# List ends ahead of the dispatch, the high expert's weights on ScalarE, the folded weights ahead of the first transposes

## The chip, the cores and the metric

The kernel runs on one core of a Trainium2 chip. The metric is the time of one execution on the device in microseconds (us). Three runs of the kernel before gave 411.24, 411.60 and 411.89 us, median 411.6 us. The profile is of one further execution, which took 410.59 us; its profiled span is 408.9 us. Five engines work side by side, each in its own program order, and meet by semaphores: TensorE (PE), VectorE (DVE), ScalarE (ACT), GpSimd (POOL) and SyncE (SP), which issues DMAs.

## What is computed

`x` is 32 x 256 tokens of 128 features: 8192 tokens, 64 tiles of 128. The reference, cut to what matters:

```python
xn = layernorm(x)
# attention branch: two paths joined by Wo
h    = silu(concat(xn[n], xn[n-w]) @ Wm1 + bm1) @ Wm2 + bm2    # w = 1..4, mean over w
attn = softmax(top8(causal(q @ k.T / sqrt(D))))                # q, k, v = xn @ Wq, Wk, Wv + biases
a    = concat(h.mean, attn @ v) @ Wo + bo
# expert branch: 8 experts, each token goes to its best 2
probs = softmax(xn @ Wg); two best, their weights normalised
f    = sum over the 2 of weight * (relu(xn @ W1[e] + b1[e]) @ W2[e] + b2[e])
out  = x + a + f
```

## The kernel before

The work comes in four stages.

**Setup and gates (0 to about 71 us).** SP loads `x` in 16 groups of four tiles (`load(g)`), then weights. TensorE transposes four weights (L556) and multiplies them into folded ones (L693 to L700): `wqk`, `wvo`, `wloc`, `bsum`, and three columns for the gate and the query. Eight batches of eight tiles run through: VectorE statistics (`statistics`, L920, `moments`, L927), GpSimd `normal` (L424 to L431, reciprocal root and shift), ScalarE `layernorm` (L783, writes `rows`), TensorE `turn` (transposes, L565), ScalarE copy to `xT` (L855), TensorE `logits` (L573), VectorE `best` (two best experts, L941 to L949), GpSimd `choose` (L470 to L489, code of the expert pair), VectorE `onehot` (L934), TensorE `ranks` (L582 to L587), VectorE `places` (L956 to L962). The batches overlap: turn t of the loop does `normal(t)` and `choose(t-2)` on GpSimd.

**Attention (about 71 to 243 us).** 16 groups of two sequences. VectorE does the top-8 search (L1069 to L1095), the neighbour sums (L1103), the chosen weights (L1110), the results (L1117) and the pair sums (L1123) of each group. After the first groups VectorE computes where the list of each expert pair begins (`list_starts`, `begin`, L981 to L986), then for a batch at a time the slot of each token (`list_slots`, L993 to L1000). GpSimd waits for each batch of slots and sends its rows to the sorted list in DRAM by indirect DMAs, 64 in all (L521). Behind them in GpSimd's program stand the list ends (`after`, 28 one-column writes, L526 to L533) and the zeroing of the 16 groups of `xT`, which becomes the accumulator `extra` (L539; each zeroing waits for TensorE's last use of that group). In step `a == 13` VectorE makes four small diagonals from `ident` (`diagonals`, L1029) and compares list positions with `begin` and `after` (`extra_masks`, L1059 to L1063).

**Extra units (about 243 to 270 us).** 27 units (`n < NX`), the tails of lists that share a tile, each with one expert. SP fetches rows of the sorted list, TensorE transposes (L663), multiplies by the first expert matrix (L679) and the second (L766), ScalarE copies (L868) and applies relu (L878), VectorE adds into `extra` (L1236, L1244).

**Walk over the 64 tiles (about 270 us to the end).** 64 units of two experts each, `low` and `high`. For each unit VectorE copies both experts' first matrices (256 columns and 2 of bias) from `w1` into one of four buffers `wcur` (`weights`, L1205; `wcur` lies over the buffer `u`, so the trace names it `u`), three units ahead of the unit whose result it finishes in the same turn. TensorE takes L663, 4 products L673 and 4 products L766 for a unit; ScalarE one copy L868 and 4 relus L878; VectorE L1236, L1219, L1252, L1259. GpSimd adds the finished tile to `out` by an indirect DMA (L547), behind a one-column write (L546) that waits for `y`. Expert numbers are read from `expert_of` into registers of VectorE and TensorE every eight units (L1274, L754).

What sets the order around the change is the order in which each engine's program is written, nothing else.

## Time and profile before

| | us |
|---|---|
| median of 3 runs (411.24 to 411.89) | 411.6 |
| profiled execution, its own time | 410.59 |
| span of its profile | 408.9 |
| TensorE busy | 361.1 (88%) |
| VectorE busy | 317.5 (78%) |
| ScalarE busy | 285.7 (70%) |
| GpSimd busy | 235.7 (58%) |
| end of the last GpSimd DMA issue on the chain | 402.3 |

Read the busy shares stage by stage. In a stage in which each engine waits now and then, the one that waits least, or whose wait ends last, sets the pace. The granted TensorE clock stands in a column of its own: 1.00 is 2.4 GHz, 0.50 is 1.2 GHz, and a value between is a stretch that holds both.

### The profile page before, as it was taken

The numbers are of one execution on the slowest core, as the hardware profiler recorded it, in microseconds if no ns is written. First come the engines' busy times: TensorE is split into PE (matmuls) and PEld (weight loads), VectorE is DVE, ScalarE is ACT, GpSimd is POOL, SyncE is SP. The second block draws the span as 40 slices with busy tenths as digits, with TensorE's granted clock in tenths as the row PEclk, the third lists the DMA queues.
The fourth block names the chain that finished last, engine by engine and source line by source line (L and its number), as shares of the span: only waits on it lengthen the run. The fifth ranks groups of instructions, "written<-read, shape, count | busy, mean of one in ns | idle before, by whom it ended". The sixth has DMA issues, their size and how long they took to land. (4 is left out here: it accounts for less than half of the span.)

```text
span 408.9 us, 9987 instructions
## 1 busy us (share of the span) xinstructions
PE 361.1 (88%) x2697; PEld 325.4 (80%) x2697; DVE 317.5 (78%) x1337; ACT 285.7 (70%) x729; POOL 235.7 (58%) x416
## 2 busy tenths in 40 slices
PE   1699999799999999999949799989999999999990
PEld 0689896577777777778728789989999999999990
DVE  2469976899999899999997826567888878888782
ACT  3676671888999988989938837766666666666660
POOL 4846866000277777777950000008888888888884
PEclk9955655999999999999978989999999999999996
DMA  5991000000122222222103222223445555554432
GB/s 147 270 265 48 2 1 2 0 1 27 34 81 72 73 73 86 88 84 72 54 1 79 55 60 63 60 53 48 67 67 69 65 68 74 66 73 65 56 35 26
DMA packets 48790, 26.85 MB, mean 66 GB/s; under 512 B 7136, under 2 KB 47584, under 8 KB 48736
## 3 DMA queue, kind: packets, MB, share of 16 engines
q1 hardware_dynamic: 37472, 17.73, 16.7%
q0 software_dynamic: 11264, 8.50, 14.8%
q8 instruction: 23, 0.38, 0.4%
q14 instruction: 31, 0.25, 0.2%
HBM read 13.52 MB, written 12.68 MB: 64 GB/s over the span
## 5 line engine op out<-in xcount | busy, mean ns | idle before, releaser
L547 POOL DMA_INDIRECT out<-y,xg x64 | 100.4, 1568 | 18.6 <-POOL idle L546 18.6
L878 ACT ACTIVATE hid<-ps,u 128x128 f32<-128x128 f32 x256 | 73.0, 368 | 44.2 <-PE ps L673 44.2
L766 PE MATMUL ps<-w,hid 128*128 (+1 forms) x620 | 85.2, 277 | 3.0 <-ACT hid L878 1.8
L521 POOL DMA_INDIRECT sorted_rows<-rows,slot x64 | 68.4, 1069 | 21.7 <-issue 19.8
L766 PEld LDWEIGHTS ps<-w,hid 128*128 128x128 f32 x620 | 76.5, 192 | 4.8 <-issue 3.4
L673 PE MATMUL ps<-xgT,u 128*128 128x128 f32 x512 | 69.3, 278 | 2.4 <-ACT hid L878 1.2
L673 PEld LDWEIGHTS ps<-xgT,u 128*128 128x128 f32 x512 | 62.1, 191 | 5.1 <-issue 2.7
L1236 DVE TENSOR_TENSOR z<-ps,b2rep 128x128 f32<-128x128 f32 x155 | 39.0, 286 | 30.6 <-PE ps L766 24.6
L546 POOL MEMSET idle<- 128x1 f32 x64 | 21.1, 329 | 49.3 <-DVE y L1259 49.3
L1205 DVE COPY u<-w 128x258 f32 x128 | 45.7, 357 | 0.1
L1103 DVE TENSOR_TENSOR u<-ps,bsb 128x512 f32<-128x512 f32 x64 | 39.7, 684 | 4.7 <-PE ps L597 3.5
L822 ACT ACTIVATE u<-u 128x2048 f32<-128x2048 f32 x16 | 30.6, 1913 | 3.2 <-DVE u L1103 2.9
L656 PE MATMUL ps<-wloc,pairs 128*128 128x128 f32 x256 | 32.0, 279 | 0.0
L656 PEld LDWEIGHTS ps<-wloc,pairs 128*128 128x128 f32 x256 | 30.7, 196 | 0.0
L868 ACT COPY xgT<-ps 128x128 f32<-128x128 f32 x91 | 25.0, 275 | 7.6 <-PE ps L663 7.4
L573 PE MATMUL ps<-wgate,xT 128*128 128x9 f32 x128 | 26.4, 345 | 2.8 <-ACT xT L855 2.8
L573 PEld LDWEIGHTS ps<-wgate,xT 128*128 128x128 f32 x128 | 25.8, 308 | 3.3 <-issue 2.2
L783 ACT ACTIVATE rows<-x,shift,rstd 128x128 f32<-128x128 f32 x64 | 25.5, 489 | 3.4 <-POOL shift L431 3.4
L626 PE MATMUL ps<-xT,q 128*128 128x128 f32 x64 | 14.8, 315 | 13.3 <-ACT e L815 13.3
L1123 DVE TENSOR_TENSOR pairs<-u 128x1024 f32<-128x1024 f32 x16 | 19.6, 1228 | 8.7 <-ACT u L822 8.5
L663 PE MATMUL ps<-ident,xg 128*128 128x128 f32 x91 | 24.6, 273 | 0.0
L626 PEld LDWEIGHTS ps<-xT,q 128*128 128x128 f32 x64 | 10.1, 198 | 16.9 <-issue 16.7
(188 smaller groups left out, 806.8 us busy)
## 6 DMA issues: line engine op xcount, KB each, us to landing
xg<-sorted_rows SPq DMA_DIRECT2D x91, 65.5 KB, 2.0
x<-in_L_attn_mu SPq DMA_DIRECT2D x16, 256.0 KB, 5.2
out<-x SPq DMA_DIRECT2D x16, 256.0 KB
w<-in_L_ffn_W SPq DMA_DIRECT2D x1, 1024.0 KB, 7.3
w<-in_L_ffn_W SPq DMA_DIRECT2D x2, 512.0 KB, 7.4
sorted_rows<-rows,slot POOLq DMA_INDIRECT x64, 2.4
out<-y,xg POOLq DMA_INDIRECT x64, 3.4
b2rep<-in_L_ffn_b SPq DMA_DIRECT2D x1, 512.0 KB, 5.2
```

What stands on the lines that cost most here:

```text
L521: pool.indirect_dma_start(sorted_rows, bass.IndirectOffsetOnAxis(ap=slot[:, j:j + 1], axis=0), rows[:, j, :], None).then_inc(sent, 16)
L547: pool.indirect_dma_start(out_rows, bass.IndirectOffsetOnAxis(ap=xg[:, n % XB, TOK:TOK + 1].bitcast(U32), axis=0), y[:, m % YB, :], None, ...
L573: last = pe.matmul(psG[b % 2][:, j * 16:j * 16 + E + 1], xT[:, b * TB + j, :], wgate[:, :], start=True, stop=True)
L656: last = pe.matmul(psLO[:, j * P:(j + 1) * P], pairs[:, g % 2, w, j * P:(j + 1) * P], wloc[:, :], start=(w == 0 and j == 0), stop=False, s ...
L673: last = pe.matmul(psH[n % 2][:, m * P:(m + 1) * P], wcur[:, n % WB, i, c * P:(c + 1) * P], xgT[:, n % 2, :], start=True, stop=True)
L766: last = pe.matmul(psY[n % 2][:, i * D:(i + 1) * D], hid[:, n % 2, i * HC + c, :], w, start=(c == 0), stop=(c == HC - 1))
L783: last = nc.scalar.activation(rows[:, b * TB + j, 0:D], x[:, b * TB + j, :], ACT.Identity, scale=rstd[:, b % 2, j:j + 1], bias=shift[:, b ...
L822: nc.scalar.activation(u4, u4, ACT.Silu).then_inc(silu_ready, 1)
L878: last = nc.scalar.activation(hid[:, n % 2, m, :], psH[n % 2][:, m * P:(m + 1) * P], ACT.Relu, bias=bias)
L1103: last = dve.tensor_tensor(u4[:, w, :, :], pa, bsb[:, g % 2, :, W - 1 - w:W - 1 - w + N], ALU.add)
L1205: last = dve.tensor_copy(wcur[:, n % WB, i, :], w1[:, bass.ds(ex, 1), :].rearrange("p a w -> p (a w)"))
L1236: last = dve.tensor_tensor(z[:, n % 2, i, :], psY[n % 2][:, i * D:(i + 1) * D], b, ALU.add)
```

## The change

Three things are changed, with the semaphores that they need.

1. GpSimd writes `after` ahead of the dispatch, as soon as `begin` is there, and no longer behind it.
2. In the walk ScalarE copies the high expert's matrix (`high_weights`), three units ahead of its own relus, and VectorE only the low one (`low_weights`). ScalarE loads the high experts' numbers into registers every eight units. TensorE waits for both copies.
3. ScalarE's queue issues the six loads that the fold needs (`wo`, four bias columns, `wgate`), ahead of ScalarE's first work; SP no longer does, so that its loads of `x` groups 2 and on stand six places earlier. TensorE does the eight fold products ahead of the first `turn`. ScalarE copies the three gate columns (`gate_setup_done`) where all seven copies stood, and the four large results behind the copies of the first `xT` (`setup_done`); TensorE waits for the first ahead of `logits(0)` and for the second ahead of `ranks(0)`.

```diff
--- before.py
+++ after.py
@@ -351,10 +353,6 @@
             load(1)
             for dst, src in ((wq, Wq), (wk, Wk), (wv, Wv), (wm2, Wm2)):
                 sp.dma_start(dst[:, :], src).then_inc(tload, 16)
-            sp.dma_start(wo[:, :, :], Wo.rearrange("(a p) d -> p a d", p=P)).then_inc(wload, 16)
-            for n, src in ((0, bq), (1, bk), (2, bv), (4, bm2)):
-                sp.dma_start(bcol[:, n:n + 1], src.rearrange("(p a) -> p a", a=1)).then_inc(wload, 16)
-            sp.dma_start(wgate[:, 0:E], Wg).then_inc(wload, 16)
             load(2)
             load(3)
             sp.dma_start(bcol[:, 3:4], bm1.rearrange("(p a) -> p a", a=1)).then_inc(mload, 16)
@@ -471,7 +469,7 @@
                 wait(pool, gd_ready, b)
                 pool.tensor_tensor(gdiff[:, :], gtop[:, b % 2, :, 0], gtop[:, b % 2, :, 1], ALU.subtract)
                 if b == 0:
-                    pool.wait_ge(setup_done, 1)
+                    pool.wait_ge(gate_setup_done, 1)
                 pool.tensor_scalar(cb[:, at], lg[:, b % 2, :, E], SCALE, qkb[:, :], ALU.mult,
                                    ALU.add).then_inc(gif_ready, 1)
                 pool.wait_ge(gif_ready, b + 1)
@@ -511,16 +509,6 @@
             choose(NB - 1)
             gates(NB - 1)
 
-            pool.wait_ge(gate_ready, NB)
...
             pool.wait_ge(begin_ready, 1)
             pool.memset(after[:, 0:1], 0.0)
@@ -532,6 +520,16 @@
                 else:
                     last = pool.tensor_copy(after[:, p:p + 1], begin[:, r:r + 1])
             last.then_inc(after_ready, 1)
+
+            pool.wait_ge(gate_ready, NB)
+            pool.wait_ge(tok_ready, 1)
+            pool.wait_ge(xn_ready, 2 * NB)
+            for b in range(NB):
+                pool.wait_ge(slot_ready, b + 1)
+                link(pool.memset(idle[:, :], 0.0))
+                for j in range(b * TB, (b + 1) * TB):
+                    pool.indirect_dma_start(sorted_rows, bass.IndirectOffsetOnAxis(ap=slot[:, j:j + 1], axis=0),
+                                            rows[:, j, :], None).then_inc(sent, 16)
 
             for g in range(NG):
                 pool.wait_ge(v_psum, g + 1)
@@ -667,6 +665,7 @@
                 wait(pe, hid_ready, n - 1)
                 if main(n):
                     pe.wait_ge(wcur_ready, n - NX + 1)
+                    pe.wait_ge(wcur_high_ready, n - NX + 1)
                     for i in range(2):
                         for c in range(HC):
                             m = i * HC + c
@@ -680,27 +679,30 @@
                                          xgT[:, n % 2, :], start=True, stop=True)
                 last.then_inc(hid_psum, 1)
 
+            pe.wait_ge(wT_ready, 1)
+            pe.wait_ge(brep_ready, 1)
+            pe.wait_ge(wload, 16 * N_WLOAD)
+            pe.matmul(ps[6][:, 0:D], wT[:, 0, :], wT[:, 1, :], start=True, stop=True)
...
+            pe.matmul(ps[5][:, 4:5], brep[:, 0, :], bcol[:, 1:2], start=True,
+                      stop=True).then_inc(fold_psum, 1)
+
             for t in range(NB):
+                if t == 3:
+                    pe.wait_ge(setup_done, 1)
+                    pe.wait_ge(place_const_ready, 1)
                 if batch(t - 3):
                     ranks(t - 3)
+                if t == 1:
+                    pe.wait_ge(gate_setup_done, 1)
                 if batch(t - 1):
                     logits(t - 1)
                 turn(t)
-                if t == 0:
-                    pe.wait_ge(wT_ready, 1)
-                    pe.wait_ge(brep_ready, 1)
-                    pe.wait_ge(wload, 16 * N_WLOAD)
...
-                    pe.wait_ge(setup_done, 1)
-                    pe.wait_ge(place_const_ready, 1)
             ranks(NB - 3)
             logits(NB - 1)
             pe.wait_ge(walk_const_ready, 1)
@@ -769,6 +771,10 @@
 
         @block.scalar
         def _(act):
+            for n, src in ((0, bq), (1, bk), (2, bv), (4, bm2)):
+                nc.scalar.dma_start(bcol[:, n:n + 1], src.rearrange("(p a) -> p a", a=1)).then_inc(wload, 16)
+            nc.scalar.dma_start(wo[:, :, :], Wo.rearrange("(a p) d -> p a d", p=P)).then_inc(wload, 16)
+            nc.scalar.dma_start(wgate[:, 0:E], Wg).then_inc(wload, 16)
             act.wait_ge(wload, 16 * N_WLOAD)
             act.wait_ge(const_ready, 1)
             for n, col in enumerate((0, 2, 4)):
@@ -845,11 +851,7 @@
                     act.wait_ge(fold_psum, 1)
                     nc.scalar.copy(wgate[:, E:E + 1], ps[5][:, 2:3])
                     nc.scalar.copy(qbias[:, :], ps[5][:, 0:1])
-                    nc.scalar.mul(qkb[:, :], ps[5][:, 4:5], SCALE)
-                    nc.scalar.copy(wqk[:, :], ps[6][:, 0:D])
-                    nc.scalar.copy(wvo[:, :], ps[6][:, D:2 * D])
-                    nc.scalar.mul(wloc[:, :], ps[6][:, 2 * D:3 * D], 1.0 / W)
-                    nc.scalar.copy(bsum[:, :], ps[6][:, 3 * D:4 * D]).then_inc(setup_done, 1)
+                    nc.scalar.mul(qkb[:, :], ps[5][:, 4:5], SCALE).then_inc(gate_setup_done, 1)
                 for h in range(2):
                     act.wait_ge(xT_psum, 2 * t + h + 1)
                     nc.scalar.copy(xT[:, t * TB + h * TG:t * TB + (h + 1) * TG, :],
@@ -857,6 +859,11 @@
                                    ).then_inc(xT_ready, 1)
                 if batch(t - 2):
                     signed(t - 2)
+                if t == 0:
+                    nc.scalar.copy(wqk[:, :], ps[6][:, 0:D])
+                    nc.scalar.copy(wvo[:, :], ps[6][:, D:2 * D])
+                    nc.scalar.mul(wloc[:, :], ps[6][:, 2 * D:3 * D], 1.0 / W)
+                    nc.scalar.copy(bsum[:, :], ps[6][:, 3 * D:4 * D]).then_inc(setup_done, 1)
                 if t == 1:
                     act.wait_ge(mload, 16 * N_MLOAD)
                     for b in range(2):
@@ -904,10 +911,29 @@
                     values(a)
                 turned_weights(a - 1)
 
+            def high_weights(n, ex):
+                m = n - NX
+                wait(act, hid_psum, NX + m - WB + 1 if m >= WB else 0)
+                wait(act, hid_ready, NX + m - WB + 1 if m >= WB else 0)
+                nc.scalar.copy(wcur[:, n % WB, 1, :], w1[:, bass.ds(ex, 1), :].rearrange("p a w -> p (a w)")
+                               ).then_inc(wcur_high_ready, 1)
+
+            act.wait_ge(pairs_ready, NG)
+            act.wait_ge(table_ready, 1)
+            act.wait_ge(eload, 16 * N_ELOAD)
+            highs = []
             for n in range(1, NU):
                 if n + 1 < NU:
                     turned_rows(n + 1)
                 hidden(n)
+                ahead_n = n + WB - 1
+                m = ahead_n - NX
+                if ahead_n < NU and main(ahead_n):
+                    if m % RM == 0:
+                        highs = nc.values_load_multi_w_load_instructions(
+                            expert_of[0:1, 1, m:m + RM], engines=(mybir.EngineType.Activation,), min_val=0,
+                            max_val=E - 1, skip_runtime_bounds_check_because="the walk names the E experts only")[1]
+                    high_weights(ahead_n, highs[m % RM])
 
         @block.vector
         def _(dve):
@@ -1197,15 +1223,12 @@
             dve.wait_ge(table_ready, 1)
             dve.wait_ge(xtable_ready, 1)
 
-            def weights(n, i, ex):
+            def low_weights(n, ex):
                 m = n - NX
-                if i == 0:
-                    wait(dve, hid_psum, NX + m - WB + 1 if m >= WB else 0)
-                    wait(dve, hid_ready, NX + m - WB + 1 if m >= WB else 0)
-                last = dve.tensor_copy(wcur[:, n % WB, i, :],
-                                       w1[:, bass.ds(ex, 1), :].rearrange("p a w -> p (a w)"))
-                if i == 1:
-                    last.then_inc(wcur_ready, 1)
+                wait(dve, hid_psum, NX + m - WB + 1 if m >= WB else 0)
+                wait(dve, hid_ready, NX + m - WB + 1 if m >= WB else 0)
+                dve.tensor_copy(wcur[:, n % WB, 0, :],
+                                w1[:, bass.ds(ex, 1), :].rearrange("p a w -> p (a w)")).then_inc(wcur_ready, 1)
 
             def gate(n):
 
@@ -1281,14 +1304,12 @@
                     biased(d, ex_of.get(d))
                     gate(d)
                 if n < NU and main(n):
-                    weights(n, 0, ex_of[n][0])
+                    low_weights(n, ex_of[n][0])
                 if d >= 0:
                     if main(d):
                         half(d)
                     else:
                         keep(d, tile_at[d])
-                if n < NU and main(n):
-                    weights(n, 1, ex_of[n][1])
                 if d >= 0 and main(d):
                     whole(d)
```

TensorE's order at the start of the program, before (L556 are the weight transposes, L565 the transposes of the first normalised rows, L693 to L700 the fold, L573 the gate logits of batch 0):

```order
1 L556 MATMUL ps<-ident,wq 128x128 [waits tload,const_ready]
5 L565 MATMUL ps<-ident,rows 128x128 [waits xn_ready]
7 L565 MATMUL ps<-ident,rows 128x128 [waits xn_ready]
9 L693 MATMUL ps<-wT 128x128 [waits wload,brep_ready,wT_ready]
16 L700 MATMUL ps<-bcol,brep 128x1
17 L573 MATMUL ps<-wgate,xT 128x9 [waits xT_ready,place_const_ready,setup_done]
```

The same place after the change (line numbers of the changed kernel: L563 is the transposes of rows, L685 to L692 the fold, L571 the logits):

```order
1 L554 MATMUL ps<-ident,wq 128x128 [waits tload,const_ready]
5 L685 MATMUL ps<-wT 128x128 [waits wload,brep_ready,wT_ready]
12 L692 MATMUL ps<-bcol,brep 128x1
13 L563 MATMUL ps<-ident,rows 128x128 [waits xn_ready]
15 L563 MATMUL ps<-ident,rows 128x128 [waits xn_ready]
17 L571 MATMUL ps<-wgate,xT 128x9 [waits xT_ready,gate_setup_done]
```

The fold has moved from between the first transposes and the first logits to ahead of both.

GpSimd's order around the dispatch, before (`idle` and `sorted_rows` alternate eight times, of which the last stands here):

```order
170 L519 MEMSET idle 128x1
171 L521 DMA sorted_rows<-rows,slot 8192x131 x8
185 L521 DMA sorted_rows<-rows,slot 8192x131 x8
186 L526 MEMSET after 128x1
187 L533 COPY after<-begin 128x1 x25
188 L531 MEMSET after 128x1 x2
189 L539 MEMSET xT 128x512 x16
```

And after the change:

```order
170 L514 MEMSET after 128x1
171 L521 COPY after<-begin 128x1 x25
172 L519 MEMSET after 128x1 x2
173 L529 MEMSET idle 128x1
174 L531 DMA sorted_rows<-rows,slot 8192x131 x8
```

The 28 writes of `after` have moved ahead of all 64 dispatch DMAs; the zeroing of `xT` now follows the last DMA directly.

ScalarE's order where the walk begins, after the change (`u<-w` is the copy of the high matrix; `hid<-ps,w` are relus of extra units, `hid<-ps,u` of the walk; before, only the rows of `xgT` and `hid` stand there):

```order
300 L933 TENSOR_LOAD expert_of
302 L918 COPY u<-w 128x258
303 L875 COPY xgT<-ps 128x128
304 L885 ACTIVATE hid<-ps,w 128x128 x2
310 L918 COPY u<-w 128x258
311 L875 COPY xgT<-ps 128x128
312 L885 ACTIVATE hid<-ps,u 128x128 x4
314 L918 COPY u<-w 128x258
```

The copy stands between a unit's relus and the next copy of transposed rows.

## Rows read from the trace of the kernel before

**Rows 1.** Windows: length; busy PE, PEld, DVE, ACT, POOL; granted clock; DMA share, GB/s

```profile
0.00:71.50 71.50, 56.20 (x332) 50.96 (x333) 46.22 (x365) 40.90 (x107) 45.36 (x170) 0.67 0.39 105
71.50:203.00 131.50, 122.05 (x854) 100.02 (x853) 119.35 (x367) 116.96 (x185) 74.63 (x102) 1.00 0.19 58
276.20:404.30 128.10, 121.57 (x1046) 117.78 (x1044) 103.06 (x435) 80.09 (x306) 107.86 (x128) 0.99 0.48 62
```

**Rows 2.** Timeline, 0 to 22 us: start, length, engine, operation [idle before, releaser]

```profile
8.13 0.98 ACT L775 ACTIVATE brep<-ones,bcol 128x128 f32<-128x128 f32 x3 [5.38 <-DMA wgate<-in_L_ffn_Wg]
9.49 3.19 ACT L783 ACTIVATE rows<-x,shift,rstd 128x128 f32<-128x128 f32 x8
...
16.62 0.16 ACT L846 COPY wgate<-ps 128x1 f32<-128x1 f32 x1 [3.94 <-PE ps L700]
...
18.36 3.23 ACT L783 ACTIVATE rows<-x,shift,rstd 128x128 f32<-128x128 f32 x8
...
18.71 2.97 PE L573 MATMUL ps<-wgate,xT 128*128 128x9 f32 x16 [2.13 <-ACT xT L855]
```

**Rows 3.** Timeline, GpSimd, 17 to 54 us

```profile
19.89 0.20 POOL L431 TENSOR_TENSOR shift<-shift,rstd 128x8 f32<-128x8 f32 x1
23.93 0.20 POOL L470 CAST gif<-gidx 128x16 f32<-128x16 uint32 x1 [3.84 <-DVE gidx L949]
...
47.27 0.20 POOL L424 TENSOR_TENSOR rstd<-mv,power 128x8 f32<-128x8 f32 x1 [0.90 <-DVE mv L927]
...
53.57 0.20 POOL L424 TENSOR_TENSOR rstd<-mv,power 128x8 f32<-128x8 f32 x1 [0.90 <-DVE mv L927]
```

**Rows 4.** Timeline, around the dispatch: VectorE's `begin` and first slots, then GpSimd

```profile
96.61 0.19 DVE L986 TENSOR_TENSOR begin<-ends,base 128x28 f32<-128x28 f32 x1
106.97 0.10 POOL L519 MEMSET idle<- 128x1 f32 x1 [35.09 <-DVE slot L1000]
...
198.10 4.92 POOL L533 COPY after<-begin 128x1 f32<-128x1 f32 x25
203.02 6.73 POOL L539 MEMSET xT<- 128x512 f32 x14
```

**Rows 5.** VectorE's diagonals: by source line, then in the timeline, and what follows

```profile
L1029 DVE TENSOR_SCALAR diag<-ident,tile_of x4: 596/5618/5809, 202.9 to 208.7; 128x64 f32<-128x64 f32 x4
209.46 1.15 DVE L1069 MAX8 top<-ps 128x8 f32<-128x128 f32 x4
218.26 1.15 DVE L1069 MAX8 top<-ps 128x8 f32<-128x128 f32 x4
229.17 1.15 DVE L1069 MAX8 top<-ps 128x8 f32<-128x128 f32 x4
210.00:214.00 4.00, 0.00 (x0) 0.02 (x1) 3.87 (x19) 3.05 (x9) 0.00 (x0) 0.56 0.00 0
```

**Rows 6.** Timeline, where the walk begins

```profile
270.55 1.13 PE L673 MATMUL ps<-xgT,u 128*128 128x128 f32 x8 [1.12 <-DVE u L1205]
276.93 1.61 POOL L547 DMA_INDIRECT out<-y,xg  x1 [0.60 <-POOL idle L546]
```

**Rows 7.** Timeline, the walk's end

```profile
400.76 1.55 POOL L547 DMA_INDIRECT out<-y,xg  x1 [0.28 <-POOL idle L546]
402.71 1.55 POOL L547 DMA_INDIRECT out<-y,xg  x1 [0.28 <-POOL idle L546]
```

**Rows 8.** Groups and source lines of the walk's copies, relus and register loads

```profile
L868 ACT COPY xgT<-ps 128x128 f32<-128x128 f32 x91 | 25.0, 275 | 7.6 <-PE ps L663 7.4
L878 ACT ACTIVATE hid<-ps,u 128x128 f32<-128x128 f32 x256 | 73.0, 368 | 44.2 <-PE ps L673 44.2
L806 ACT ACTIVATE bsb<-ps,bcol 128x512 f32<-128x512 f32 x16 | 10.8, 672 | 1.1 <-PE ps L595 1.0
L1205 DVE COPY u<-w x128: 279/296/630, 269.6 to 395.3; 128x258 f32 x128
L1274 DVEq TENSOR_LOAD <-expert_of x16: 594/597/612, 267.9 to 380.1; - x16
```

More of the change, by code:

```diff
@@ L217, in program @@
         fold_psum = sem("fold_psum")
+        gate_setup_done = sem("gate_setup_done")
         setup_done = sem("setup_done")
@@ L296, in program @@
         wcur_ready = sem("wcur_ready")
+        wcur_high_ready = sem("wcur_high_ready")
         hid_psum = sem("hid_psum")
@@ L512, in _ @@
             gates(NB - 1)
-            pool.wait_ge(gate_ready, NB)
-            pool.wait_ge(tok_ready, 1)
-            pool.wait_ge(xn_ready, 2 * NB)
-            for b in range(NB):
-                pool.wait_ge(slot_ready, b + 1)
-                link(pool.memset(idle[:, :], 0.0))
-                for j in range(b * TB, (b + 1) * TB):
-                    pool.indirect_dma_start(sorted_rows, bass.IndirectOffsetOnAxis(ap=slot[:, j:j + 1], axis=0),
-                                            rows[:, j, :], None).then_inc(sent, 16)
             pool.wait_ge(begin_ready, 1)
```

15 lines of the change are left out of this document (6 added, 9 removed).

## The prediction

> **What bounds the kernel now.** I read the windows by stage first, then the timeline of each stage and the waits in it, and last the chain of work that ended last. The first 71.5 us show no engine full: TensorE 56.2 us of them, at a mean clock of 0.67, VectorE 46.2, GpSimd 45.4 [rows 1]. The batches form a loop through all engines. In its steady part GpSimd starts `normal` every 6.30 us (47.27, 53.57) and each time waits 0.9 us for VectorE's moments, which stand behind a one-hot that waits for GpSimd's own `choose` [rows 3]. So the loop's rate is not TensorE's and I expect no batch to get faster. What counts is when the loop starts: ScalarE's first normalised rows wait until 9.49 us because its `brep` waited 5.38 us for the last load of the fold, `wgate` [rows 2]; the second batch's rows start at 18.36, the first logits at 18.71; and GpSimd's first `choose` stood idle 3.84 us for the best experts of batch 0 [rows 2, 3].
>
> From 71.5 to 203 us VectorE is the bound, 119.35 of 131.5 us [rows 1], so any shift of the setup is passed on whole, to the dispatch too, whose start hangs on VectorE's slots (GpSimd idle 35.09 us until 106.97, [rows 4]). Then comes one hole. VectorE's four diagonals of 64 columns need 0.6 us each at most (the shortest took 596 ns), but two of them took 5.6 to 5.8 us by the source-line view [rows 5]. They lie from 202.9 on, beside the 14 zeroings of `xT` on GpSimd, 203.02 to 209.75 [rows 4]. The durations overlap, so the real loss is one block of 5.7 us, from 203.02 to the start of the last at 208.7. Behind it TensorE has nothing at all in 210 to 214 us and the clock is a mean of 0.56 there [rows 5].
>
> In the walk TensorE has 121.6, GpSimd 107.9, VectorE 103.1 and ScalarE 80.1 of 128.1 us [rows 1]. Busy shares mislead here: GpSimd's issue of 1.55 us and the 0.4 us around it, with its one-column write, repeat every 1.95 us (400.76, 402.71; [rows 7]). From the first issue, 276.93, to the last, 402.71, there are 63 steps in 125.78 us [rows 6, 7], that is 1.997 each. The walk is bound by GpSimd, with 125.78 - 63 x 1.95 = 2.93 us in which it came late. Its end is its first `y` plus 63 steps.
>
> **The change, part by part.**
>
> *List ends.* 28 tiny writes take 4.92 us [rows 4]. They move to behind `begin` (96.61 + 0.19), so from 96.9 to about 101.9, in GpSimd's idle stretch that lasts to 106.97 [rows 4]: cost nothing, with 5 us to spare. If that cover were gone they would delay the dispatch by what is missing, at most 4.9. The dispatch keeps its start and its end (198.1 on the old clock), and the 14 zeroings follow at once: 13 of the groups have been free since TensorE finished group 12, and the 14th by the time its turn comes, since at 203.02 all 14 ran without a gap [rows 4]. At 6.73 / 14 = 0.48 each [rows 4] they end near 204.8. VectorE arrives at 202.9 as before. It was let go after the twelfth write (12 x 0.48 = 5.7 after 203.02), which is 203.8 in the new order; at worst it waits for all, 204.8. Before it was 208.7. Gain 4.0 to 4.9 us; I take 4.5.
>
> The Trainium skill, page "SBUF — State Buffer", section "Who interferes with whom", says that VectorE's two-port operations (copy, tensor_scalar between SBUF tensors) and GpSimd take one shared port pair as an exclusive lock, for one instruction. By that sentence alone the loser would wait for one zeroing, 0.5 us, and moving them would give nothing; that is the third rival below. The row with its 5.6 us speaks against it: the lock lasted through a run of twelve.
>
> *TensorE's clock behind the hole.* From the best scores at 218.26 to the next at 229.17 VectorE took 10.9 us; the step from 209.46 to 218.26 took 8.8 [rows 5], and about 0.5 us of table reading (an estimate, two short operations) belongs to the longer one. So 10.9 - 9.3 = 1.6 us went into waits on slow or late products. With 2 us of idle where 6 were, I expect full clock, and take these 1.6 (0 to 1.6).
>
> *Setup.* Six loads leave SP's queue and stand at ScalarE's head, where nothing else is due before `brep`. They are issued while SP issues the first of `x` and the four other weights, so `brep` can't run later than its 8.13 us; I guess 6 to 7. VectorE's and GpSimd's first statistics don't change. ScalarE then no longer has `brep` and the copy `wT` between it and the first rows, which start when the shift is there, near 8.9, not at 9.49 [rows 2]: 0.6 gained. TensorE does the fold from about 8, beside ScalarE's 3.2 us of rows. So ScalarE's wait of 3.94 us for the fold [rows 2] goes too, and two short waits for the transposes, which TensorE does right behind the rows, come back (0.4). The four large copies leave the path ahead of the logits (0.6, an estimate from four copies by the 275 ns kind, half overlapped, [rows 8]). That is 0.6 + 3.94 - 0.4 + 0.6 = 4.7: logits near 14.0 instead of 18.71. The second batch's rows come right behind the copies, near 14.8 instead of 18.36, and their inputs are in time, six SP issues earlier than before. Next is GpSimd's first `choose`. The best experts come 4.7 earlier, at 19.2, and GpSimd has just ended `normal(2)` (19.89 + 0.20, [rows 3]), perhaps 0.2 earlier than before. Its idle 3.84 us is gone and its own list is next: that caps the gain at 3.84 + 0.2 = 4.0. Everything from `normal(3)` on moves by this. The other end is 0, if what GpSimd's row waited for comes from somewhere I don't see. I take 4.0, since each step of it has a row.
>
> The Trainium skill, "DMA: Bandwidth & Descriptors", section "Issuing engines are not separate DMA queues", says that a second issuing engine saves only issue time. That is all I count; should the six loads hold back `x` groups 0 and 1, the shift would be later by the same amount.
>
> *The weight copies.* VectorE drops one copy of 296 ns in each of 64 units, ScalarE gains one. The trace has no ScalarE copy of 258 columns from SBUF: the nearest rows are 275 ns (128 columns from PSUM) and 672 ns (512 with a bias) [rows 8]. I take 0.40, between them by columns. ScalarE idles 44.2 / 64 = 0.69 us per unit on TensorE [rows 8], so that a unit of 2.00 costs it 1.31. 0.40, and a register load every eight units (597 ns on VectorE, [rows 8], so 0.07), fit into 0.69. At 0.67 it would be 0.74 and ScalarE would be the bound. Whoever waits on this copy has three units' time, so its place behind the relus is no wait for TensorE.
>
> At the walk's start TensorE waited 1.12 us for VectorE's pair of copies [rows 6]. The second copy and the extra unit's addition ahead of it drop out of that wait, 0.5 us as an estimate of twice the copy's 296 ns [rows 8]. But ScalarE's register load (0.6) and copy (0.4) three units earlier push relus of extra units by up to 0.5 us: I count 0.4 of gain (0 to 0.6). In the walk VectorE's `y` comes about 0.25 us earlier, and one of two port takers is gone (up to 630 ns when it collided, [rows 8]); GpSimd's 2.93 us of lateness should shrink by a third: 1.0 (-1.0 to 2.9). The floor of 63 x 1.95 = 122.9 us stays.
>
> **Sum.** 4.0 + 4.5 + 1.6 + 0.4 + 1.0 = 11.5 us. 410.59 - 11.5 = 399.1 for the profiled execution, whose span of 408.9 leaves 1.7 outside. It lay 1.0 below the median of 411.6, so the median comes to 400.1 us.
>
> **Rivals.**
> 1. *The setup gives little.* The loop has several entries, and GpSimd's list may set more of them than I see, or the half clock (0.67 mean) may make TensorE the bound of the early batches. If the loop starts only 1 us earlier, 4.0 becomes 1.0: 403.1. For it: GpSimd writes its constants between the first three `normal`, which no part of the change touches. Against: the 3.84 us of idle in the same list.
> 2. *ScalarE becomes the bound of the walk, and the kernel slower.* Place: between the relus of a unit and the relus of the next. A unit is 1.31 us + copy + 0.07; if the copy costs 0.67 and two hand-overs to and from TensorE (0.1 to 0.2 each) come to lie in the cycle, it is 2.25 us, 64 x 0.30 = 19 us more, and 400.1 + 1.0 + 19 = 420. It eats the whole gain from a unit of 1.95 + 11.5 / 64 = 2.13 us on. At 2.0 us, copy slow but no hand-overs, it costs 3 to 4: 404. Against: the nearest rows put the copy at 0.40.
> 3. *The hole stays.* If VectorE waits for one write only and the 5.7 us have another cause, or if the earlier zeroings catch another two-port operation of the same length, 4.5 and 1.6 fall out: 406.2. Against: VectorE's other operations from 198 to 203 read or write PSUM or are sums of two tensors, and the sums beside GpSimd's `after` copies ran at their usual length.
>
> **How the numbers follow.** Forecast 0.62; rival 1 0.14; rival 3 0.12; rival 2 mild (404) 0.08, rival 2 in full 0.03; nothing measurable 0.01. This kernel's measurement tells 0.2%, 0.8 us, from no change. The first four are faster: 0.96; same 0.01; slower 0.03. The likeliest's own range is 397.5 to 402.5 from its bounds (setup 3.4 to 4.6, hole 4.0 to 4.9, clock 0 to 1.6, walk and start 0 to 3.5). The range goes up to 406 to take in rivals 1 and mild 2 and most of 3: 396.8 to 406.
>
> **What would show it.** In the profile after: first logits near 14 us and the GpSimd's first cast of expert indices near 20 instead of 23.93, without its 3.84 us of idle; attention's first sums at 67.5 instead of 71.5. The `after` copies before the first dispatch DMA; the diagonals' longest under 2 us; ScalarE without its long wait on VectorE there, and full clock behind it. ScalarE's copies near 0.40 us, with waits on TensorE in the walk still there, 0.2 to 0.3 us each; GpSimd's first issue near 266.5 and its steps at 1.95. It is wrong if steps in the walk exceed 2.0 us, if the diagonals still take 5 us, or if the first `choose` waits again.

## The result, and the profile after

The median after the change is 408.2 us (9 runs, 407.45 to 409.6); before it is 411.46 us in the same session (9 runs). The ratio is 0.9946, 95% interval 0.9926 to 0.9965, so the kernel is faster by 0.5%, about 2.2 us (by the two medians 3.3 us; the differences below go by the ratios unless it is said otherwise). The forecast was 400.1 us with a range of 396.8 to 406: the sign is right, the size is not, and the time lies outside the range, nearest to the rival "the hole stays" (406.2).

"The hole" is the stretch in which VectorE stands in one operation, held up beside GpSimd's zeroings. The profiled execution took 409.6 us, its span 407.8 (before: 410.59 and 408.9). First the windows, columns as in [rows 1]; the first and the last are those of [rows 1], the second is the stretch behind the new hole, the third covers 3 us near attention's end:

```profile
0.00:71.50 71.50, 59.76 (x353) 54.16 (x354) 48.37 (x369) 42.47 (x107) 45.69 (x172) 0.79 0.39 105
203.00:209.50 6.50, 6.27 (x34) 6.05 (x35) 5.87 (x17) 4.11 (x5) 0.53 (x1) 0.59 0.14 42
236.00:239.00 3.00, 3.00 (x16) 3.00 (x16) 0.00 (x0) 0.00 (x0) 0.00 (x0) 0.50 0.19 54
276.20:404.30 128.10, 118.37 (x1036) 116.13 (x1034) 90.35 (x371) 96.56 (x361) 108.64 (x127) 0.98 0.50 62
```

There is again a stretch of low clock around 205 us, as before the change behind its hole [rows 5]. The timeline says why. First GpSimd, then VectorE:

```profile
104.32 0.10 POOL L529 MEMSET idle<- 128x1 f32 x1 [6.69 <-DVE slot L1026]
105.21 1.27 POOL L531 DMA_INDIRECT sorted_rows<-rows,slot  x1 [0.79 <-POOL idle L529]
...
191.22 0.96 POOL L531 DMA_INDIRECT sorted_rows<-rows,slot  x1 [0.30 <-issue]
192.18 6.11 POOL L537 MEMSET xT<- 128x512 f32 x13
...
191.40 0.15 DVE L1049 TENSOR_SCALAR tile_of<-tile_of 128x1 f32<-128x1 f32 x1
191.47 6.85 DVE L1076 TENSOR_SCALAR xtilef<-xtilef 128x28 f32<-128x28 f32 x1
198.68 1.15 DVE L1095 MAX8 top<-ps 128x8 f32<-128x128 f32 x4
207.48 0.73 DVE L1055 TENSOR_SCALAR diag<-ident,tile_of 128x64 f32<-128x64 f32 x4
208.55 1.15 DVE L1095 MAX8 top<-ps 128x8 f32<-128x128 f32 x4
219.23 1.15 DVE L1095 MAX8 top<-ps 128x8 f32<-128x128 f32 x4
228.41 1.15 DVE L1095 MAX8 top<-ps 128x8 f32<-128x128 f32 x4
```

The four diagonals, of which the longest took 5.8 us before [rows 5], are back at 0.73 together. The hole has moved one attention step earlier: a `tensor_scalar` of 28 columns, the first of `extra_rows`, takes 6.85 us and ends (198.32) where the 13 zeroings end (198.29). The same operation took 0.17 us before the change (at 193.57). Behind it the step from 208.55 to 219.23 is 10.7 us long, as the one behind the old hole was 10.9. At the last MAX8 VectorE is 0.76 us ahead of before (229.17, [rows 5]), although it was 2.1 ahead at `tile_of` (193.50 before).

The setup, ScalarE and TensorE and GpSimd in order of time:

```profile
7.97 0.99 ACT L781 ACTIVATE brep<-ones,bcol 128x128 f32<-128x128 f32 x3 [2.73 <-DMA wgate<-in_L_ffn_Wg]
9.46 3.19 ACT L789 ACTIVATE rows<-x,shift,rstd 128x128 f32<-128x128 f32 x8
13.08 0.16 ACT L852 COPY wgate<-ps 128x1 f32<-128x1 f32 x1 [0.43 <-PE ps L692]
15.62 3.55 PE L571 MATMUL ps<-wgate,xT 128*128 128x9 f32 x16 [0.77 <-ACT xT L857]
21.41 0.20 POOL L468 CAST gif<-gidx 128x16 f32<-128x16 uint32 x1 [1.04 <-DVE gidx L975]
69.20 2.48 DVE L1129 TENSOR_TENSOR u<-ps,bsb 128x512 f32<-128x512 f32 x4 [2.88 <-PE ps L595]
```

ScalarE's wait for the fold is down from 3.94 us [rows 2] to 0.43, the logits start 3.1 us earlier than 18.71, GpSimd's first cast 2.5 earlier than 23.93 [rows 3], attention's first sums 2.3 earlier than 71.54.

The walk: its start and end in the timeline, and two groups of the page:

```profile
269.65 1.13 PE L672 MATMUL ps<-xgT,u 128*128 128x128 f32 x8 [0.35 <-ACT hid L885]
275.71 1.60 POOL L545 DMA_INDIRECT out<-y,xg  x1 [0.59 <-POOL idle L544]
401.54 1.57 POOL L545 DMA_INDIRECT out<-y,xg  x1 [0.28 <-POOL idle L544]
L918 ACT COPY u<-w 128x258 f32 x64 | 27.0, 422 | 0.2 <-issue 0.2
L885 ACT ACTIVATE hid<-ps,u 128x128 f32<-128x128 f32 x256 | 73.0, 368 | 23.7 <-PE ps L672 23.4
```

It starts 1.22 us earlier than 276.93 [rows 6], and its 63 steps take 125.83 us, as long as before (125.78). ScalarE still waits on TensorE, half as long as in [rows 8].

### The profile page after: what moved, and what is told of

Read it like the earlier page. It is cut to its first block and busy times, and to the rows that moved or that the text cites. A ratio compares the mean times of both kernels' runs of the same rounds, so it can differ in the third digit from the quotient of the medians.

```text
span 407.8 us, 10121 instructions
## 1 busy us (share of the span) xinstructions
PE 361.6 (89%) x2697; PEld 327.0 (80%) x2697; DVE 305.9 (75%) x1273; ACT 304.5 (75%) x793; POOL 233.8 (57%) x416
## 5 line engine op out<-in xcount | busy, mean ns | idle before, releaser
L531 POOL DMA_INDIRECT sorted_rows<-rows,slot x64 | 67.2, 1050 | 19.8 <-issue 17.1
L544 POOL MEMSET idle<- 128x1 f32 x64 | 43.8, 684 | 47.5 <-DVE y L1282 47.5
L672 PE MATMUL ps<-xgT,u 128*128 128x128 f32 x512 | 68.3, 277 | 1.4 <-ACT hid L885 1.2
L571 PE MATMUL ps<-wgate,xT 128*128 128x9 f32 x128 | 26.9, 349 | 1.4 <-ACT xT L857 1.4
L571 PEld LDWEIGHTS ps<-wgate,xT 128*128 128x128 f32 x128 | 26.3, 313 | 2.2 <-issue 1.1
L918 ACT COPY u<-w 128x258 f32 x64 | 27.0, 422 | 0.2 <-issue 0.2
```

The source lines that it names most:

```text
L531: pool.indirect_dma_start(sorted_rows, bass.IndirectOffsetOnAxis(ap=slot[:, j:j + 1], axis=0), rows[:, j, :], None).then_inc(sent, 16)
L544: link(pool.memset(idle[:, :], 0.0))
L571: last = pe.matmul(psG[b % 2][:, j * 16:j * 16 + E + 1], xT[:, b * TB + j, :], wgate[:, :], start=True, stop=True)
L672: last = pe.matmul(psH[n % 2][:, m * P:(m + 1) * P], wcur[:, n % WB, i, c * P:(c + 1) * P], xgT[:, n % 2, :], start=True, stop=True)
```

## The experiments

**1. The parts one by one.** Each is put alone on the kernel before. List ends:

```diff
+ (begin's wait, the 28 writes of after, after_ready)   # here, ahead of the dispatch
  for b in range(NB):  ...  indirect_dma_start(sorted_rows, ...)
- (begin's wait, the 28 writes of after, after_ready)
```

> The kernel before with one part of the change alone: the list ends are written ahead of the dispatch. Theory (the block of about 6 us is made by GpSimd's run of twelve zeroings, and by whichever two-port operation of VectorE comes into it): the dispatch's last DMA ends 3 to 6 us earlier than 198.06, near 194; the zeroings begin there, and VectorE's step of xrows (tensor_scalar and copy on 28 columns) is caught if it comes after their start; then one of its operations shows 5 to 7 us and the time falls by 0 to 1.5 us only (410 to 411.5). If the step has passed by then, nothing is caught and the time falls by 5 to 6 us (405.5). Rival (VectorE's block has to do with the list ends themselves or with the diagonals): the diagonals show 5.6 us again at their old place whatever the zeroings do, and the time doesn't move (411.5).

405.0 us, ratio 0.9845 (0.9818 to 0.9872). GpSimd, then VectorE:

```profile
107.55 1.27 POOL L532 DMA_INDIRECT sorted_rows<-rows,slot  x1 [0.79 <-POOL idle L530]
194.58 0.95 POOL L532 DMA_INDIRECT sorted_rows<-rows,slot  x1 [0.30 <-issue]
195.53 6.62 POOL L540 MEMSET xT<- 128x512 f32 x14
...
193.57 0.17 DVE L1051 TENSOR_SCALAR xtilef<-xtilef 128x28 f32<-128x28 f32 x1
202.91 0.74 DVE L1030 TENSOR_SCALAR diag<-ident,tile_of 128x64 f32<-128x64 f32 x4
```

The second branch of the theory holds. `xtilef` passes 2.0 us ahead of the zeroings, the diagonals come 0.8 us behind them, nothing is caught, and the gain is 6.4 us. The rival falls.

Weight copies:

```diff
-  VectorE, for each unit: copy wcur[..., 0, :] and wcur[..., 1, :]
+  VectorE: wcur[..., 0, :]      ScalarE, behind its relus: wcur[..., 1, :]
```

> The kernel before with one part alone: the high expert's weights copied by ScalarE. Theory (the walk is bound by GpSimd's 1.95 us a unit): only the walk's start gains, the first issue comes 0.7 to 0.9 us earlier than 276.93, the 63 steps still take 125.8 us, time 410.7. Rival (VectorE's lateness was what made 125.8 out of 122.9): the 63 steps take 123 to 124.8, time 408.5 to 409.5. Rival (the forecast's ScalarE as bound): steps above 2.0 us, time over 413.

410.39 us, ratio 0.9973 (0.9953 to 0.9992), and the hole at its old place (diagonals from 202.88, the longest 5.50 us). From the first `z` (VectorE's first sum in the extra units) to GpSimd's first issue of the walk it takes 32.9 us (before 33.6), so 0.7 gained at the start; the 63 steps take 125.07, 0.7 less. Neither rival: the walk gains less than the second says and ScalarE is no bound.

Early fold:

```diff
+  ScalarE issues the six loads; TensorE folds ahead of turn(0); four copies behind batch 0
-  SP issues them; TensorE folds behind turn(0); all seven copies ahead of batch 0's xT
```

> The kernel before with one part alone: the six loads issued by ScalarE and the weights folded ahead of the first rows. Theory: attention's first sums come 2.3 us earlier than 71.54, and all of it reaches the end, because the hole stays where it was (diagonals, one of them 5 to 6 us) and everything shifts by the same: time 409.1. Rival (the loads' contention makes later x groups late, or the shift is lost again in the hole because the dispatch doesn't shift with VectorE): 410.5 to 411.5.

404.99 us, ratio 0.9837 (0.98 to 0.9875), far more than either forecast:

```profile
196.97 6.73 POOL L536 MEMSET xT<- 128x512 f32 x14
199.34 3.89 DVE L1034 TENSOR_SCALAR diag<-ident,tile_of 128x64 f32<-128x64 f32 x4
```

The first sums come 3.9 us earlier (67.65), but the zeroings 6.05 earlier than 203.02 [rows 4] and VectorE's diagonals only 3.6 (202.90), so VectorE meets them later in their run and loses 3.2 us instead of 5.7. The hole is not a constant; its size goes with where VectorE meets the run, and with where in the run it is let in, of which more under "Why the prediction failed".

So each of two parts alone is worth about 6.5 us, and both together, with the third, 2.2.

**2. The meeting avoided.** One call moved:

```diff
   if a == 11:
       pairs_ahead()
       extra_tiles()
+      extra_rows()
   if a == 12:
       tiles_of()
-      extra_rows()
```

> The changed kernel with extra_rows called at a == 11 instead of 12, so that VectorE's last copies and tensor_scalars of the table (but one of one column) are done one attention step before GpSimd's zeroings start at 192.2. Nothing else differs. Theory (run of zeroings locks out a two-port operation): no VectorE operation of that kind takes over 2 us between 185 and 215 us, the diagonals stay at 0.25 us each, TensorE keeps full clock there, and the time falls by 6 to 7 us to 401 to 402.5. It is 2 to 3 us less if the one-column tensor_scalar of tile_of is caught instead. Rival (the block has another cause, as the wait for a semaphore or the dispatch's own transfers): another operation of VectorE shows 6 us at the same time, 408.

399.12 us, ratio 0.9705 (0.9683 to 0.9726): the whole of the change is worth 12 us once nothing stands in the zeroings' way.

```profile
190.84 6.11 POOL L537 MEMSET xT<- 128x512 f32 x13
191.34 0.15 DVE L1049 TENSOR_SCALAR tile_of<-tile_of 128x1 f32<-128x1 f32 x1
191.41 1.15 DVE L1095 MAX8 top<-ps 128x8 f32<-128x128 f32 x4
194.27 0.15 DVE L1121 TENSOR_TENSOR ebias<-negrow,lnden 128x4 f32<-128x4 f32 x1
200.41 0.74 DVE L1055 TENSOR_SCALAR diag<-ident,tile_of 128x64 f32<-128x64 f32 x4
219.59 1.15 DVE L1095 MAX8 top<-ps 128x8 f32<-128x128 f32 x4
265.27 1.60 POOL L545 DMA_INDIRECT out<-y,xg  x1 [0.60 <-POOL idle L544]
391.11 1.57 POOL L545 DMA_INDIRECT out<-y,xg  x1 [0.28 <-POOL idle L544]
```

The zeroings run as before, beside a `tensor_scalar` of one column (`tile_of`, 191.34), MAX8s from PSUM and a sum of two SBUF tensors (`ebias`), none of them longer. So not every `tensor_scalar` is held: this one of one column took its usual 0.15 us within the run. (The Trainium skill, "SBUF — State Buffer", "Who interferes with whom", lets a VectorE operation with two SBUF inputs collide with a GpSimd instruction that reads, not with one that only writes; the 0.15 us of `ebias` agree.) TensorE's granted clock from 203 to 209.5 us is 1.00, where it was 0.59.

**3. What ends the lock.** The changed kernel, `xtilef` in the way, with a gap behind each zeroing:

```diff
   pool.memset(tiles(extra, g), 0.0).then_inc(extra_zero, 1)
+  pool.wait_ge(extra_zero, g + 1)
```

> The changed kernel, with GpSimd waiting after each zeroing for that zeroing's own end before it issues the next; the zeroings are the same and start at the same place. Theory A (the lock lasts while GpSimd's writes follow each other without a gap): VectorE's tensor_scalar of xtilef gets in at the first gap and takes under 1.2 us instead of 6.85; the time falls to about 401. Theory B (VectorE loses to the whole series however it is spaced, since a two-port operation waits until GpSimd's queue is quiet): it takes 6.5 to 7.5 us again, and the time stays at 408 to 409.

401.59 us, ratio 0.9762 (0.9742 to 0.9781). The run of 13 takes 1.4 us longer, and VectorE is let through:

```profile
190.42 0.96 POOL L531 DMA_INDIRECT sorted_rows<-rows,slot  x1 [0.30 <-issue]
191.38 7.52 POOL L537 MEMSET xT<- 128x512 f32 x13
...
190.68 0.68 DVE L1077 TENSOR_SCALAR xtilef<-xtilef 128x28 f32<-128x28 f32 x1
191.39 0.56 DVE L1079 CAST xtile<-xtilef 128x28 uint32<-128x28 f32 x1
191.48 0.49 DVE L1080 TENSOR_SCALAR xrow<-xtilef 128x28 uint32<-128x28 f32 x1
191.71 1.15 DVE L1096 MAX8 top<-ps 128x8 f32<-128x128 f32 x4
```

`xtilef` stood as far ahead of the run as in the changed kernel (0.71 us there, 0.70 here), and took 0.68 us instead of 6.85. Its 0.68 us lie beside the dispatch's last DMA, not beside a zeroing: it ends at 191.35, the DMA at 191.37, the first zeroing starts at 191.38. (In the kernel before, `xrow` too ends with a dispatch DMA, 194.26 and 194.28.) The three operations behind it show what the gap does: they ended at 191.95 to 191.99, where the first zeroing had ended at 191.91 and the second started at 191.97. They were held for one zeroing and let in before the next. Theory A holds in that: with a semaphore wait behind each zeroing VectorE is held for one, not for the run. Why `xtilef` itself was let in ahead of the first zeroing here, and was not in the changed kernel, where it stood in the same place, no run settles.

The other way, ten zeroings spread over the dispatch:

```diff
   for b in range(NB):
       ...  # eight indirect DMAs
+      for g in ((0, 1, 2) if b == 0 else (b + 2,)):
+          zero(g)
-  for g in range(NG):
+  for g in range(NB + 2, NG):
       zero(g)
```

> The changed kernel with ten of the sixteen zeroings put between the dispatch's batches (groups 0 to 2 behind batch 0, then group b + 2 behind batch b), where GpSimd waits for slots anyway (19.8 us in all); six stay behind the dispatch, of which three are free when it ends. Theory (the block is as long as the run of zeroings that it meets): the run at the dispatch's end is four long, 2.0 us; the xtilef operation takes at most 2.1 us, single operations beside the others under 1 us; the dispatch ends at 192 as before; time 401 to 403.5. Rival (the zeroings delay the dispatch by their 10 x 0.5 us and hit other operations): the last dispatch DMA ends at 195 or later, time 405 or more.

399.78 us, ratio 0.9705 (0.9676 to 0.9734): as good as experiment 2, but not as the theory said. The rival was right on the dispatch: its last DMA ends at 195.77, 3.6 us later than in the changed kernel, so the ten zeroings, over 5 us of work, fitted into GpSimd's waits only in small part. That cost nothing, and it took the four remaining zeroings out of `xtilef`'s way (191.30, 0.17 us).

**4. What the copies and the loads are worth without a hole.** Experiment 2's kernel, with both copies back on VectorE:

> The changed kernel with extra_rows one step early, and with both weight copies back on VectorE: list ends and early fold only. It prices the weight copies where no hole disturbs. Theory (the walk is bound by GpSimd, the copies only touch its start): 0.5 to 1.5 us slower than the same kernel with the split, 399.9 to 400.6; the walk's 63 steps at 125.6 to 127. Rival (the copies are worth more, hidden by the hole's scatter so far): 401.5 or more. Rival (they cost): 398.5 or less.

401.52 us, ratio 0.9752 (0.9734 to 0.9769), so the copies are worth 0.5% (1.9 us) here: 0.7 at the walk's start and 1.4 in its 63 steps (127.21 against 125.84). The rival with the larger price holds, just.

Experiment 2's kernel with the six loads back on SP:

```diff
-  ScalarE: bcol (4), wo, wgate
+  SP, behind wq, wk, wv, wm2: wo, bcol (4), wgate
```

> The changed kernel with extra_rows one step early, and with the six loads back on SP's queue in their old place; the fold stays ahead of the first rows. Theory (the loads on a second queue make the weights to be transposed land 1.0 to 1.5 us later, 7.05 instead of 6.02, and the first rows wait for GpSimd's shift, so that the move of the loads gains nothing by itself): brep at 8.1, rows(0) at 9.5, first logits at 15.0 to 15.3, time 398.9 to 399.8. Rival (the early loads are what lets the fold lie ahead): first logits at 16 or later, time 400 to 401.5.

400.02 us, ratio 0.9716 (0.9692 to 0.974), which can't be told from experiment 2; the time is just inside the rival's range, the logits lie between the two theories.

```profile
8.22 0.98 ACT L781 ACTIVATE brep<-ones,bcol 128x128 f32<-128x128 f32 x3 [5.47 <-DMA wgate<-in_L_ffn_Wg]
9.58 3.19 ACT L789 ACTIVATE rows<-x,shift,rstd 128x128 f32<-128x128 f32 x8
15.87 3.56 PE L575 MATMUL ps<-wgate,xT 128*128 128x9 f32 x16 [0.77 <-ACT xT L857]
```

The fold's place in the order carries the setup's gain: attention's first sums come at 69.50, in the range of the kernels that have the loads on ScalarE (67.65 to 69.67). The loads move `brep` by 0.9 us (7.36 in experiment 2), and the first rows by nothing, as they wait for GpSimd's `shift` at 9.55 there. The logits come 0.9 us later than with the loads on ScalarE (15.01), more than I had expected.

**5. The list ends' other effect.** In each kernel so far with the list ends ahead of the dispatch the walk's DMAs take 1.57 us and its steps 1.96; in the others 1.55 and 1.95. The changed kernel with its list ends back behind the dispatch:

> The changed kernel with the list ends back behind the dispatch: early fold and ScalarE's copies alone. Theory of the hole (the run of zeroings starts at a time of its own, and only what stands in it counts): the zeroings start at 197.0 as with the fold alone, the diagonals are caught in part, 3 to 4 us, and xtilef is not caught; 403 to 404.5, which is faster than with all three parts (408.2). On the walk, theory W (whatever makes a GpSimd DMA of the walk take 1.57 instead of 1.55 us goes with the list ends' place): steps of 1.95 and 63 of them in 125.0 to 125.3. Rival of W (it goes with the hole or with chance): 1.57 and 1.96 here too.

405.43 us, ratio 0.9852 (0.9829 to 0.9874), 2.8 us faster by medians than the change with all its parts. The diagonals take 3.89 us together (200.52, zeroings from 198.13), and the second step behind them 12.0 (MAX8 at 213.38 and 225.36), 1.0 more than with the fold alone; the time is 0.9 above the theory's range. The walk's steps are 1.95, the 63 take 125.04. The mechanism of both theories holds, the time of the first does not. Then experiment 2's kernel, with copies put where the list ends were:

```diff
+  for p in range(1, NP):                                  # behind the dispatch
+      pool.tensor_copy(spare[:, p:p + 1], begin[:, p:p + 1])
   for g in range(NG):  ...  # zeroings
```

> The changed kernel with extra_rows one step early, and with 27 copies of one column into an unused tile behind the dispatch, where the list ends' writes stood before; the list ends themselves stay ahead. It asks what lengthened the walk's DMA from 1.55 to 1.57 us. Theory C (what GpSimd runs between the dispatch and the zeroings matters): 1.55 and 1.95 again, the 63 steps near 125.1, time 0.7 us under 399.1. Theory D (what stood ahead of the dispatch, or the dispatch's first issue after 0.79 instead of 2.74 us, sets it): 1.57 and 1.96 stay, 399 to 400. Should the later zeroings (from 195.7) catch the diagonals at 200.4, that adds 1 to 2 us on top, seen as a diagonal over 1 us.

398.6 us, ratio 0.9688 (0.9671 to 0.9704); the time can't be told from experiment 2's, but the steps can: 1.95, and 124.96 us for all. Theory C: 27 idle copies between dispatch and zeroings, over 70 us ahead of the walk, take 0.9 us off it. Why, no run tells.

Two more versions. The first takes all the lessons so far and drops the list ends' move:

```diff
+  zeroings spread (as above), extra_rows at a == 11
-  list ends ahead of the dispatch   (again behind it)
```

> A version meant to be the fastest: early fold and ScalarE's copies of the change, list ends behind the dispatch as before the change, ten zeroings between the dispatch's batches, extra_rows one step early. Theory: no VectorE operation caught for over 1 us, walk in 125.1 with steps of 1.95, time 398 to 399. Rival (the list ends come too late behind the dispatch and its zeroings, from 195.8 to 200.7, and VectorE's masks wait for them, or the three zeroings behind them catch the diagonals): 400 to 401.5.

406.25 us, ratio 0.9847 (0.9815 to 0.9878): the rival, and worse than it said. GpSimd, then VectorE:

```profile
198.69 1.61 POOL L525 DMA_INDIRECT sorted_rows<-rows,slot  x1 [0.30 <-issue]
...
204.99 0.19 DVE L1092 TENSOR_TENSOR xto<-xpos,after 128x28 f32<-128x28 f32 x1 [2.42 <-POOL after L536]
```

The dispatch ends at 200.3, so VectorE waits 2.42 us for the list ends: ahead of the dispatch they have no one waiting. The wait is the smaller part of the price. Behind it TensorE's granted clock is 0.50 from 209.4 to 216.2 us, and the step from 214.12 to 226.48 takes 12.4 us where experiment 2's took 9.3; a second stretch of half clock (233.3 to 236.7) costs 1.6 more.

The second is experiment 2's kernel without GpSimd's one-column write in each step of the walk:

```diff
   pool.wait_ge(y_ready, m + 1)
-  link(pool.memset(idle[:, :], 0.0))
   pool.indirect_dma_start(out_rows, ...)
```

> The changed kernel with extra_rows one step early, and without the one-column write that GpSimd makes ahead of each of the walk's 64 DMAs; the DMA itself waits for y. It tests that the walk is bound by GpSimd's own sequence. Theory: step = DMA 1.57 + issue gap 0.30 (as in the dispatch, where DMAs follow each other) = 1.87, 63 x 0.09 = 5.7 us less, 393.5. Rival (a DMA that waits on a semaphore by itself pays for it, as the dispatch's first with its 2.74 us): steps of 2.2 or more, 415 or more.

395.97 us, ratio 0.9621 (0.9602 to 0.9641): the fastest version here. The group of the walk's DMAs by line, and the last of them:

```profile
L544 POOL DMA_INDIRECT out<-y,xg x64 | 99.8, 1559 | 69.9 <-DVE y L1281 54.3 <-issue 15.5
387.84 1.56 POOL L544 DMA_INDIRECT out<-y,xg  x1 [0.30 <-issue]
```

The step is 1.86 us (median) where it was 1.96, and the time falls by 3.2 us by medians against experiment 2, so the walk was GpSimd's, as the forecast said. The 63 take 121.85, not 118, and the theory's 393.5 us was 2.5 too low: the idle of 54.3 us holds 46.26 ahead of the first DMA, and the other 8 are waits for `y`, steps of up to 2.63 us in which VectorE comes late.

## Why the prediction failed

**The hole, 4.5 us: wrong, and most of the error.** The step that failed is "The dispatch keeps its start and its end". With the list ends alone its first DMA starts 2.3 us earlier (107.55 against 109.81): 0.79 us stand between GpSimd's short write and it, where 2.74 stood after GpSimd's wait of 35.09 [rows 4]. The last starts 2.5 earlier. (Whether the small writes ahead or the shorter wait, 6.7 us, makes the gap small, no run separates; with the list ends behind the dispatch it was 2.61 to 2.87 in all five kernels.) In the changed kernel the last DMA starts 5.9 us earlier (191.22 against 197.11), of which the setup's shift explains 2.3 and the earlier first DMA 2.3; the rest the dispatch gained on the way.

The second failure is in the list of what could be caught. Rival 3 named the mechanism ("if the earlier zeroings catch another two-port operation") and was set aside by a look at VectorE's operations from 198 to 203 us alone. `xtilef`, at 193.57 on the old clock, was in no list. By the forecast's own terms the zeroings would have come at 198.1 - 4.0 = 194.1 and `xtilef` at 193.57 - 4.0 = 189.6, 4.5 us apart. They came at 192.18 and 191.47. Each of the two errors of 1.9 us would have been harmless alone; list ends alone leave 2.0 us between them.

The kind of cause was right: a run of zeroings holds a two-port operation for far longer than one zeroing. The Trainium skill, page "SBUF — State Buffer", section "Who interferes with whom", has the lock held for one instruction: the 6.85 us beside 13 writes (before: 5.7 beside 12 of 14) disagree, the three operations of experiment 3 that waited for one zeroing agree. How long a run holds is not one rule. The held operations were let in at the run's end in the changed kernel (198.32, run to 198.29) and with the copies alone (208.38, run to 208.32). In the three others they were let in after the twelfth of 14 writes, a good microsecond before the end: at 208.7 before the change, at 202.7 with the fold alone, at 203.8 without the list ends. There VectorE got in between two writes without a wait between them; the thirteenth write is longer for it, and the fourth diagonal (0.60 us) is held for that one write:

```profile
208.61 0.63 POOL L539 MEMSET xT<- 128x512 f32 x1
```

So the forecast's "after the twelfth write" was read rightly for the kernel before and does not carry over; what lets VectorE in stays open. Of the diagonals three were held, not two (5.81, 5.68 and 5.56 us); since they overlap, the loss is the same.

**TensorE's clock behind it, 1.6 us: not gained, as the hole stayed.** In experiment 2 the second step behind the diagonals takes 9.3 us (210.28 to 219.59), before it took 10.9: the 1.6 were sized right.

**Setup, 4.0 us: mis-sized, 2.3 in the profile, 1.9 to 3.9 over the ten other kernels with the early fold.** The rows do not start at 8.9 but at 9.46 to 9.6. In the changed kernel they stand right behind `wT`, and where `brep` comes at 7.4 they wait for GpSimd's `shift`. "VectorE's and GpSimd's first statistics don't change" failed: they are 0.5 us later (`normal(0)` at 7.03, before 6.50), and the weights to be transposed land at 7.54 instead of 6.02, with six more loads in flight beside them. With the loads back on SP (experiment 4) both return, to 6.41 and 6.00. The Trainium skill, "DMA: Bandwidth & Descriptors", section "Issuing engines are not separate DMA queues", has a second issuing engine save only the time to issue; these landings agree. The logits came at 15.6 instead of 14.0, and `choose(0)` still had 1.04 us of idle, so its cap of 4.0 was not reached. That TensorE is not the loop's bound held: from 19.5 to 37 us its granted clock is 1.00 after and 0.50 before, and the batches' period stays 6.3 us.

**Walk's start, 0.4: right in kind, 0.7 measured.** From the first `z` to the first issue 33.6 us became 32.8. TensorE's wait of 1.12 us [rows 6] is 0.35.

**Walk, 1.0: nothing measured, from two effects that cancel.** The copies do give 0.6 to 1.4 us. The list ends' move, for which no term stood in the sum, costs 0.8 us with them and 1.4 to 1.6 without. Each DMA is 0.012 us longer, which is 0.7 to 0.8 us over 63 steps; without the copies GpSimd also comes late more often, the rest. ScalarE's copy at 0.42 us was forecast at 0.40, and rival 2 fell with it.

**Where the time went, changed kernel against experiment 2.** At `tile_of` they are level (191.40, 191.34). The next MAX8 is 7.3 us later (198.68, 191.41), the last 8.8 (228.41, 219.59), the first `z` 10.4 (242.87, 232.43): 7.3 for the hole (0.5 of it the operations that experiment 2 had done earlier), 1.5 behind it, and 1.6 in a second stretch of half clock, 236 to 239 us, which experiment 2's profile doesn't have. By medians it is 9.1. Such a second stretch, and the 1.3 to 1.6 us that it costs between the last MAX8 and the first `z`, stands in eight of the fourteen profiles, before among them, and in kernels with and without a hole; what starts it stays open. It comes and goes within one kernel too, as far as mean clocks tell: of the spread zeroings' four runs (experiment 3) two show a mean granted clock of 0.96 and two of 0.94, 2.2 us apart. So it is scatter in any comparison of single profiles.

**The range.** The bounds given for the likeliest case add up to 397.0 to 404.2 us, not to 397.5 to 402.5, and the setup's upper bound of 4.6 lies above its own cap of 4.0. The measured time lies outside of either.

## What to carry to other kernels

Where GpSimd issues a run of writes without gaps, list every two-port operation of VectorE in the whole stretch in which the run could land, not only at its forecast place: two improvements that each shift one side can bring about the meeting that each alone avoids. Price a moved block's effect on what it was in front of, the first issue after a long wait above all. If a run can't be kept clear of VectorE, break it with a semaphore wait between its writes, or move the small operation, which here took one call moved and was worth 9 us.

## What the runs showed of the hardware

- A `tensor_scalar` of 28 columns was held 6.85 us by 13 GpSimd writes of 512 columns in a row. With a semaphore wait between the writes, three operations of 28 columns were held for one write only (0.43 to 0.56 us). MAX8s from PSUM, a small `tensor_tensor` in SBUF and a `tensor_scalar` of one column ran beside the writes unhindered.
- The hold ended with the run in two kernels and after the twelfth of 14 writes in three.
- Beside an indirect DMA of GpSimd a `tensor_scalar` of 28 columns took 0.39 us instead of 0.17 and ended with the DMA (`xrow`, before the change; `xtilef`, 0.3 us earlier beside the same DMA, took 0.17); in experiment 3's first kernel `xtilef` took 0.68 and ended with the DMA.
- GpSimd's first indirect DMA started 2.6 to 2.9 us after its short write where the engine had waited 35 us for it, and 0.79 us after it where small writes had gone ahead and the wait was 6.7 us.
- Indirect DMAs over 70 us behind a block of 25 to 27 one-column copies took 1.55 to 1.56 us each, and 1.57 where only full-width zeroings stood between dispatch and walk; without the short write in each step, 1.56 there too.
- An indirect DMA that waits on a semaphore by itself took 1.86 us a step in the walk; with the short write ahead of it the step was 1.96.
